# Ends and starts of stages in a two-layer transformer kernel: Pool's drain, semaphore clears, small DMAs and a two-deep output projection

**Profile.** How to read it: one execution, slowest core, us unless ns; L and a number is a source line. 1 busy time by engine, 2 the same in 40 slices (tenths; PEclk the granted TensorE clock), 3 DMA queues, 4 the chain that set the end, 5 groups by cost and what they waited for, 6 DMA issues and landing times. The chain is left out here.

```text
span 2574.3 us, 39299 instructions
## 1 busy us (share of the span) xinstructions
PE 2215.2 (86%) x12968; PEld 1404.0 (55%) x12968; DVE 1698.4 (66%) x2697; ACT 1275.8 (50%) x2451; POOL 871.4 (34%) x1055
## 2 busy tenths in 40 slices
PE   3886999999999999986799779972899999999991
PEld 1673233333333333325577546642788888888880
DVE  4784878778777878844688668863455555555555
ACT  1231477666767767773223244421455555555452
POOL 3344223221230311200655422444344434444340
PEclk8896799999999999998899889985999999999995
DMA  4359503150413400002000100013453433444326
GB/s 169 98 156 182 88 2 47 23 68 2 67 15 55 48 21 3 2 1 70 33 0 0 32 1 1 33 38 139 144 173 130 149 128 128 161 160 138 126 73 206
DMA packets 126575, 200.16 MB, mean 78 GB/s; under 512 B 13696, under 2 KB 98688, under 8 KB 124992
## 3 DMA queue, kind: packets, MB, share of 16 engines
q1 hardware_dynamic: 109696, 141.45, 16.6%
q0 software_dynamic: 15600, 52.25, 10.7%
q10 hardware_dynamic: 1104, 4.20, 1.2%
HBM read 150.97 MB, written 46.88 MB: 77 GB/s over the span
## 5 line engine op out<-in xcount | busy, mean ns | idle before, releaser
L905 DVE TENSOR_REDUCE tile_max<-p_m 128x2 f32<-128x1024 f32 (+3 forms) x640 | 651.4, 1060 | 150.1 <-PE p_m L767 78.7
L867 ACT ACTIVATE probs<-p_s 128x512 f32<-128x512 f32 (+3 forms) x1280 | 597.3, 534 | 247.9 <-PE p_s L776 243.0
L2061 PE MATMUL p_up<-f_xT,f_w 128*128 128x512 f32 (+1 forms) x2304 | 463.2, 350 | 8.2 <-POOL f_w L2224 8.2
L2061 PEld LDWEIGHTS p_up<-f_xT,f_w 128*128 128x128 f32 x2304 | 368.3, 189 | 58.8 <-issue 8.6
L714 POOL TENSOR_SCALAR_AFFINE_SELECT probs<-probs 128x128 f32<-128x128 f32 x512 | 145.7, 294 | 724.2 <-ACT probs L867 715.5
L763 PE MATMUL p_m<-ka,qa 96*128 96x512 bf16 (+3 forms) x1280 | 363.9, 367 | 29.5 <-PEq L330 17.4
L776 PE MATMUL p_s<-qa,ka 99*128 99x512 bf16 (+3 forms) x1280 | 353.8, 353 | 19.6 <-DMA qa<-max_scr 8.3
L2224 POOL TENSOR_TENSOR f_w<-f_raw,f_w 128x1024 fp32r<-128x1024 f32 x96 | 231.6, 2416 | 408.0 <-ACT f_w L2113 408.0
L790 PE MATMUL p_o<-probs,va 128*32 128x512 f32 (+3 forms) x2560 | 302.4, 544 | 0.3 <-POOL probs L714 0.3
L2076 PE MATMUL p_y<-f_w,f_hidden 128*128 128x256 f32 x1872 | 256.3, 283 | 28.9 <-DVE f_hidden L2178 14.6
L2076 PEld LDWEIGHTS p_y<-f_w,f_hidden 128*128 128x128 f32 x1872 | 237.7, 188 | 50.9 <-issue 31.7
(11 more groups left out here) (251 smaller groups left out, 2579.5 us busy)
## 6 DMA issues: line engine op xcount, KB each, us to landing
f_raw<-in_W1a SPq DMA_DIRECT2D x24, 1024.0 KB, 6.1
f_raw<-in_W1b SPq DMA_DIRECT2D x24, 1024.0 KB, 8.5
f_raw<-in_W SPq DMA_DIRECT2D x24, 1024.0 KB, 11.2
qk_scr<-parts SPq DMA_DIRECT2D x48, 256.0 KB, 2.5
qa<-qk_scr POOLq DMA_DIRECT2D x42, 256.0 KB, 15.4
ka<-qk_scr POOLq DMA_DIRECT2D x42, 256.0 KB, 17.2
v_scr<-wqkv_raw SPq DMA_DIRECT2D x32, 256.0 KB, 3.3
g_ys<-y_rows SPq DMA_DIRECT2D x16, 512.0 KB, 8.8
```

What stands on the lines that cost most here:

```text
L867: nc.scalar.activation(probs[:, (buf * UNITS + n) % NPROBS, h, lo:CH], p_s[:, s_bank(("exp", HG * n + h), buf), lo:CH], ACT.Exp, scale=DH ...
L905: nc.vector.tensor_reduce(out=tile_max[:, 2 * hp:2 * hp + 2, i, bank], in_=p_m[:, at_bank, :, 0:width], op=ALU.max, axis=AX.X).then_inc(ma ...
L2061: last = nc.tensor.matmul(p_up[:, f % 2, ab, 0:size], w1[:, wh, ab * KT + kt, f * P:(f + 1) * P], xT[:, t % 2, xh, kt, 0:size], start=(kt, ...
```

**Old kernel.**

| what | us |
|---|---|
| median of the runs | 2572.04 |
| the profiled execution, its own time | 2576.07 |
| its span in the trace | 2574.3 |
| TensorE busy | 2215.2 (86%) |
| VectorE busy | 1698.4 (66%) |
| ScalarE busy | 1275.8 (50%) |
| Pool busy | 871.4 (34%) |
| attention: last instruction (VectorE) ends | 1166.00 |
| output projection: first instruction (ScalarE), first load (SP) | 1171.05, 1172.09 |
| output projection: last instruction (VectorE) ends | 1227.61 |
| top-1 experts: first instruction (VectorE), first load (SP) | 1227.92, 1228.81 |
| layer 1: Pool has the inverse deviation ready | 1473.98 |
| layer 1: last instruction (VectorE) ends | 1785.79 |
| layer 1: the ten stores of zeros, issue of the first to end of the last issue | 1769.62 to 1786.73 |
| routed experts: last VectorE instruction ends | 2518.52 |

**Computes.**

```python
x = x + ga * L0_attn(layernorm(x) * (1 + ca) + sa)      # 16 heads of 16; ends in out @ W_o.T
x = x + gb * L0_ffn(layernorm(x) * (1 + cb) + sb)       # x + expert_w[argmax(x @ gate_w.T)] @ x
x = x + ga1 * L1_attn(layernorm(x) * (1 + ca1) + sa1)   # silu(u) * mix(silu(v)), @ o_w.T, + residual
x = x + gb1 * L1_ffn(layernorm(x) * (1 + cb1) + sb1)    # sum over the top 2 of 8 experts: (silu(a) * b) @ W2
# x: 2 x 2048 x 256 float32; the modulation vectors come from two small products
```

**Patch.** In three stages whose Pool issues DMAs (attention, layer 1, routed experts) the block ends without Pool's drain. The semaphores of a stage are cleared by SP in the next stage, behind its first loads. In layer 1 the zero stores are split between the queues of SP and ScalarE, and VectorE's copy of the token numbers, which waits for the last of twelve loads, moves from the start of its stream to the first routing group. The output projection has two buffers for `still`, `aT` and both PSUM tiles, transposes one chunk ahead, and is unrolled. The weights of the top-1 experts are loaded and split inside the output projection.

```diff
+def clear_last_stage(sp):
+    for sem in Mem.cleared:
+        sp.sem_clear(sem)
 def end_stage(nc):
-    for sem in Mem.of_stage:
-        nc.sync.sem_clear(sem)
     for sem in Mem.cleared:
         nc.release_semaphore(sem)
     Mem.of_stage, Mem.cleared = [], Mem.of_stage
```

```diff
 # attention, layer 1, routed experts
-        with nc.Block() as block:
+        with nc.Block(no_gpsimd_drain=True) as block:
 # output projection
-        still = m.sb("o_still", [P, TPC, D])
-        aT = m.sb("o_aT", [P, KT, CH])
+        still = m.sb("o_still", [P, 2, TPC, D])
+        aT = m.sb("o_aT", [P, 2, KT, CH])
-        p_t = m.ps("o_pt", [P, KT, CH])
-        p_o = m.ps("o_po", [P, TPC, D])
+        p_t = m.ps("o_pt", [P, 2, KT, CH])
+        p_o = m.ps("o_po", [P, 2, TPC, D])
+                sp.dma_start(ew.raw_gate[:, :, :], a["gateT"].rearrange("(k p) n -> p k n", p=P)).then_inc(e_loaded, 16)
+                sp.dma_start(ew.iota[:, :], a["iota8"]).then_inc(e_loaded, 16)
+                sp.dma_start(ew.raw[:, :, :], a["expertT"].rearrange("(k p) n -> p k n", p=P)).then_inc(e_loaded, 16)
+                clear_last_stage(sp)
+                # Pool: gate and four banks, rest = raw - rounded
+                # ScalarE:
+                keep(0)
+                keep(1)
+                for i in range(NCH):
+                    copy(i)
+                    if i + 2 < NCH:
+                        keep(i + 2)
+                    if i == NCH - BANKS - 1:
+                        act.wait_ge(e_loaded, 16 * E_LOADS)
+                        nc.scalar.activation(ew.gate[:, HI, :, :], ew.raw_gate[:, :, :], ACT.Copy).then_inc(e_high, 1)
+                    if NCH - BANKS - 1 <= i < NCH - 1:
+                        round_bank(i - (NCH - BANKS - 1))
+                # TensorE:
+                turn(0)
+                pe.wait_ge(w_loaded, 16)
+                for i in range(NCH):
+                    if i + 1 < NCH:
+                        turn(i + 1)
                     pe.wait_ge(aT_ready, i + 1)
-                    if not first(i):
-                        pe.wait_ge(scaled, i)
+                    if i >= 2:
+                        pe.wait_ge(scaled, i - 1)
 # layer 1
+        def zero_tails(engine, experts, part):
+            engine.wait_ge(tails_ready, 1)
+            engine.dma_start(k.x_slots[E1 * REGION + part * HT:E1 * REGION + (part + 1) * HT, :].rearrange("(p u) d -> p (u d)", p=P),
+                             zeros).then_inc(tails_zeroed, 16)
+            for e in experts:
+                at_row = engine.value_load(k.tails[0:1, e:e + 1], min_val=0, max_val=NSLOT - ST)
+                engine.dma_start(k.x_slots[bass.ds(at_row, HT), :].rearrange("(p u) d -> p (u d)", p=P), zeros).then_inc(tails_zeroed, 16)
+                clear_last_stage(sp)
-                for e in range(E1 + 1):
-...
+                zero_tails(sp, range(E1 // 2), 0)
                 sp.wait_ge(tails_zeroed, 16 * (E1 + 2))
+                zero_tails(act, range(E1 // 2, E1), 1)
                     if g == 0:
                         dve.wait_ge(route_loaded, 16 * ROUTE_LOADS)
+                        c_own.add(nc.vector.tensor_copy(row_ids[:, :, 0], token_no))
-                dve.wait_ge(route_loaded, 16 * ROUTE_LOADS)
-                c_own.add(nc.vector.tensor_copy(row_ids[:, :, 0], token_no))
```

More of the change, by code:

```diff
@@ L959, in _, with __init__, bank, output_projection @@
                 divide(NS - 1, CPS - 1, 0)
-def output_projection(nc, a, k):
+class ExpertWeights:
+    def __init__(self, nc, m):
+        self.raw, self.raw_gate = m.sb("c_raw", [P, KT, E0 * D]), m.sb("c_raw_gate", [P, KT, E0])
+        self.w = m.sb("w_expert", [P, 2, KT, E0 * D], F32R)
+        self.gate = m.sb("w_gate0", [P, 2, KT, E0], F32R)
+        self.iota = m.sb("iota_e", [P, E0])
+    def bank(self, x, bank):
+        return x[:, :, bank * CH:(bank + 1) * CH]
+BANKS = E0 * D // CH
+def output_projection(nc, a, k, ew):
     with ExitStack() as stack:
@@ L976, in output_projection, with rows_of @@
         scaled, x1_ready = m.sem("o_scaled"), m.sem("o_x1_ready")
+        e_loaded, e_high, e_ready = m.sem("o_e_loaded"), m.sem("o_e_high"), m.sem("o_e_ready")
+        E_LOADS = 3
+        def rows_of(i):
+            return slice(i * TPC, (i + 1) * TPC)
         with nc.Block() as block:
@@ L979, in _, with load @@
             def _(sp):
-                def load(i, par):
-                    sp.dma_start(xin[:, par, :, :],
-                                 a["x"][at(i, CH, CH), :].rearrange("(u p) d -> p u d", p=P)).then_inc(x_loaded[par], 16)
+                def load(i):
+                    sp.dma_start(xin[:, i % 2, :, :],
+                                 a["x"][i * CH:(i + 1) * CH, :].rearrange("(u p) d -> p u d", p=P)).then_inc(x_loaded[i % 2], 16)
                 sp.dma_start(w[:, :, :], a["woT"].rearrange("(k p) n -> p k n", p=P)).then_inc(w_loaded, 16)
-                load(0, 0)
@@ L986, in _ @@
[L986 to L990, removed]
+                load(0)
+                load(1)
+                sp.dma_start(ew.raw_gate[:, :, :], a["gateT"].rearrange("(k p) n -> p k n", p=P)).then_inc(e_loaded, 16)
+                sp.dma_start(ew.iota[:, :], a["iota8"]).then_inc(e_loaded, 16)
+                sp.dma_start(ew.raw[:, :, :], a["expertT"].rearrange("(k p) n -> p k n", p=P)).then_inc(e_loaded, 16)
@@ new lines, in _ @@
+                clear_last_stage(sp)
+                for i in range(2, NCH):
+                    sp.wait_ge(x1_ready, i - 1)
+                    load(i)
+                sp.wait_ge(e_loaded, 16 * E_LOADS)
+            @block.gpsimd
+            def _(pool):
+                pool.wait_ge(e_high, 1)
+                nc.gpsimd.tensor_tensor(ew.gate[:, LO, :, :], ew.raw_gate[:, :, :], ew.gate[:, HI, :, :],
+                                        ALU.subtract).then_inc(e_ready, 1)
+                for bank in range(BANKS):
+                    pool.wait_ge(e_high, bank + 2)
+                    nc.gpsimd.tensor_tensor(ew.bank(ew.w[:, LO, :, :], bank), ew.bank(ew.raw, bank), ew.bank(ew.w[:, HI, :, :], bank),
+                                            ALU.subtract).then_inc(e_ready, 1)
+                pool.wait_ge(e_ready, 1 + BANKS)
@@ L992, in _ @@
             @block.scalar
             def _(act):
-                def chunk(i):
-                    if not first(i):
-                        act.wait_ge(turned, i)
-                    nc.scalar.activation(still[:, :, :], k.x[:, at(i, TPC, TPC), :], ACT.Copy).then_inc(still_ready, 1)
-                    act.wait_ge(turned, i + 1)
-                    if not first(i):
-                        act.wait_ge(product, i)
-                    nc.scalar.activation(aT[:, :, :], p_t[:, :, :], ACT.Copy).then_inc(aT_ready, 1)
@@ L1003, in _, with keep, copy @@
-                chunk(0)
-                with act.Fori(1, NCH) as i:
-                    chunk(i)
+                def keep(i):
+                    if i >= 2:
+                        act.wait_ge(turned, i - 1)
+                    nc.scalar.activation(still[:, i % 2, :, :], k.x[:, rows_of(i), :], ACT.Copy).then_inc(still_ready, 1)
+                def copy(i):
+                    act.wait_ge(turned, i + 1)
+                    if i >= 2:
+                        act.wait_ge(product, i - 1)
+                    nc.scalar.activation(aT[:, i % 2, :, :], p_t[:, i % 2, :, :], ACT.Copy).then_inc(aT_ready, 1)
@@ new lines, in round_bank @@
+                def round_bank(bank):
+                    nc.scalar.activation(ew.bank(ew.w[:, HI, :, :], bank), ew.bank(ew.raw, bank), ACT.Copy).then_inc(e_high, 1)
+                keep(0)
[9 more added lines that the diff above has]
+                        round_bank(i - (NCH - BANKS - 1))
@@ L1007, in _, with turn @@
             @block.tensor
             def _(pe):
-                def chunk(i):
+                def turn(i):
                     pe.wait_ge(still_ready, i + 1)
+                    if i >= 2:
+                        pe.wait_ge(aT_ready, i - 1)
                     for kt in range(KT):
                         for u in range(TPC):
-                            last = nc.tensor.transpose(p_t[:, kt, u * P:(u + 1) * P], still[:, u, kt * P:(kt + 1) * P],
+                            last = nc.tensor.transpose(p_t[:, i % 2, kt, u * P:(u + 1) * P], still[:, i % 2, u, kt * P:(kt + 1) * P],
@@ L1019, in chunk @@
                     for u in range(TPC):
                         for kt in range(KT):
-                            last = nc.tensor.matmul(p_o[:, u, :], aT[:, kt, u * P:(u + 1) * P], w[:, kt, :],
+                            last = nc.tensor.matmul(p_o[:, i % 2, u, :], aT[:, i % 2, kt, u * P:(u + 1) * P], w[:, kt, :],
                                                     start=kt == 0, stop=kt == KT - 1)
                     last.then_inc(product, 1)
-                pe.wait_ge(w_loaded, 16)
-                chunk(0)
@@ L1027, in _ @@
-                with pe.Fori(1, NCH) as i:
-                    chunk(i)
```

(31 more changed lines are left out.)

**After the run.** The edit saved 1.7% of the run time.

The changed kernel takes 2527.06 us (median of four runs, 2524.06 to 2529.5), the kernel before 2571.53 us (median of the four runs beside them). The ratio is 0.9829 with an interval of 0.9812 to 0.9846: 44.5 us less. The forecast was 2537 us with a range from 2528 to 2550, so the time lies 0.9 us under the range.

The account below looks back on a forecast made before the run. Idle seams between stages and the output projection's one-chunk chain were taken as the bounds. Savings of 7.7 + 6 + 6 + 5 + 6 + 6, about 37 us, less 3, led to 2537 us, between 2528 and 2550.

Parts of the forecast that it names:

- Nothing runs beside the seams: Between stages every engine stands idle, so whatever time is cut there shortens the whole kernel.
- Attention to output projection: Without drain and clears ahead of the loads, the first multiplication starts near 1170.4 instead of 1178.07: 7.7 us saved.
- Seven periods of the output projection: In the output projection, seven chunk periods taking 41.4 us come to some 35 two deep: 6 us saved.
- Early expert weights: Top-1 experts: with Pool's four subtractions done earlier, the first tile follows the transposition at 1237: about 6 us saved.
- Layer 1's start: VectorE waits for the table until 1479.42 though the deviation is ready at 1473.98: 5 us saved.
- Layer 1's end: Without late zero stores, drain and some forty clears, the next load comes near 1788 instead of 1793.84: 6 us saved.
- Routed experts' end: Of 13.3 us from last addition to first load, the scatters must keep about half: 6 us saved.
- 3 us off for waits that shift: Deduction of 3 us from the summed savings of about 37, for waits that shift rather than vanish.
- The way to the other side: Undrained Pool delays next stages and the deeper projection's clock drops, losing all gains: near 2578 us; slower given 0.02.
- The six terms: Savings at four seams, in the output projection and at the top-1 experts: 7.7 + 6 + 6 + 5 + 6 + 6, about 37 us.

**Why the prediction was right in its direction and short in its size.**

The main cause of the 44.5 us is silence at the ends of stages that the change takes away, together with a pipeline in the output projection that overlaps more than was forecast: in the two traces the stretches between the stages give 33.9 us and the output projection 11.3. Taken back alone, Pool's drain costs 17.6 us (2544.69 us), the two-deep output projection 11.7 (2538.76), the placement of the clears 5.7 (2532.77), the moved copy of the token numbers 7.5 (2534.55; 3.8 by its trace), and the two queues for the zero stores 1.9 (2528.99, not told apart from nothing). The early expert weights were not taken back alone; the traces give them 3.9 us.

- **Nothing runs beside the seams, so what is cut there comes off the end.** Right. The stages' bodies kept their lengths within 0.3 us, and all savings behind attention add up to 44.7 us, as the medians have it.
- **Attention to output projection, 7.7 us.** Right: 7.0, since the first product comes 5.1 us after attention and not 4.4. With the drain put back the first instruction comes 4.60 us after attention instead of 0.39.
- **Seven periods of the output projection come to 35 us, 6 us saved.** This is the step that failed most: they come to 30.1 us, and the stretch gave 11.3. The forecast added the durations 3.72 and 1.04 of TensorE's rows to 4.76 us a chunk, 33.3 for seven, and put 35 without saying what the other 1.7 are for. The steady period is 4.33 us, since neighbouring TensorE rows overlap by 0.33 and a product takes 3.62 when nothing stalls it; the first period is 5.0, and the last two products, with no transposes between them, follow at 3.5 us. One deep again, the stretch takes 50.1 us instead of 38.2.
- **Early expert weights, 6 us, since Pool's subtractions hold back the first tile's products.** Wrong in its ground, and too high: 3.9 us, and 0.2 in the rest of the stage. Pool held nothing back: the first tile's first twelve products take 5.47 us in both kernels, at half clock, and those of the last banks came after Pool was done. The wait was on ScalarE, which rounded all the weights (3.88 us) before it evicted the first transposed tile; that eviction came 3.8 us after the transposition, and now comes at once. And the products cannot follow the transposition directly, as the forecast had it: after the change 2.9 us still pass from its start to the first product, with ScalarE's copy, VectorE's rest and the gate product in between. This is read from the two traces; no run took it back alone.
- **Layer 1's start, 5 us.** Right: 5.5, of which the copy alone is 3.8; the other 1.7 come from loads that go out and land earlier, 1.1 of it by the clears that no longer stand ahead of them.
- **Layer 1's end, 6 us, since the routing chain ends at 1785.8 either way.** Wrong in its ground, and too small: 9.7 us, 9.0 against a second profile of the kernel before. The 18.8 us of VectorE's routing chain, in the profile that the forecast was read from, were a disturbance; in the other seven profiles, the kernel before included, it takes 14.1 to 14.2. It bounded nothing: in the disturbed profile SyncE's slowed stores of zeros ended last, 1.8 us behind Pool's drain, and in the undisturbed profile of before 11.95 us pass between its end and the next load, with the drain for 5.4 of them and 42 clears for 2.9, and 2.98 us pass in the changed kernel. The two queues for the zeros, which the forecast counted with, give 0.9 when taken back.
- **Routed experts' end, 6 us.** Too small: 7.8. The drain is 6.4 us of it and the clears 1.3, and these two are simply added, as the drain begins after the last scatter has landed. The forecast kept "about half" of 13.3 us for the scatters; they need 5.5.
- **3 us off for waits that shift.** They did not come back as time. Two drains shifted, 7.5 us long to the end of the output projection and 6.4 us to the combine stage, where Pool is idle anyway.
- **The way to the other side: a held-up Pool and a lower clock in the deeper projection, so that all is lost again.** Neither came. Pool's first work after attention waits for ScalarE, and the granted clock over the output projection is 0.98 against 0.95 before.

The six terms came to 36.7 us and measured 45.2, and the 3 us taken off were not lost: 11.5 us too little. The bodies of the stages gave 0.5 of that back, and the sum was itself set down 1.3 us too low, since 2572.04 - 33.7 is 2538.3 and not 2537. This is the miss of 10 us, and the time fell just under the range.

Part of the sum is left open: the parts taken back one by one, with the trace's 3.9 for the weights, give 40.6 us by the stretches and 48.3 by the medians, with 44.5 measured in one. The medians' intervals are wide enough (some 4 us each) to hold the difference, and the joint effects that were seen (the table's load behind the clears, 1.7 us) are small.

**What to carry to other kernels.**

Look at each seam for what ends last and what begins first, and write down everything in between with its own length, queue instructions too: here a drain that no busy time shows was 16 to 18 us of 2571. A drain left out comes back at the next drained block, so look there for an engine that is idle anyway. Look, too, at the order of an engine's own stream: work put ahead of a short eviction holds up everything behind it, here by 3.8 us. For an engine whose rows overlap, the sum of durations can be too long (4.76 us against a period of 4.33); take the period from two starts of a stretch in which the engine never waits. And before a chain's length carries a forecast, compare its like operations with one another: pairs that follow at 1.06 us where their neighbours follow at 0.2 are a sign of that one execution.

**What the runs showed of the hardware that was not expected.**

- Pool's drain takes 5.3 to 8.0 us at the seams here (7.97 at the end of attention, 5.38 at the end of layer 1, 6.42 at the end of the routed experts), and 0.84 us at the end of the top-1 stage, in which Pool issues no DMA. Its length goes by what Pool did since its last drain, in whatever stage: at the end of the output projection it takes 7.49 us with attention's drain left out and 0.05 with it put back. That it is the DMAs of that earlier work which make it long is argued from this pattern, not shown by a run.
- Clearing a semaphore takes SyncE 0.06 to 0.08 us each (23 in 1.3 us, 42 in 2.9, 22 in 1.8), and the other engines do not wait for it: before the change ScalarE starts the output projection at 1171.05, while the clears run from 1171.03 to 1172.05.
- In one execution of the kernel before, from 1771 to 1782 us, instructions of SyncE and waits of VectorE took 0.7 us each or twice that, register operations of 0.03 to 0.2 us among them. It came once at this size in eight profiles; its cause is open. It cost the profiled time some 0.7 us (stretch 26.83 against 26.14), as the stores of zeros then ended 1.8 us behind Pool's drain, which ends last otherwise.
- The stretches at half clock in attention differ from execution to execution, from 10.2 to 27.3 us with the same code, and move the stage by 10 us. Of the three profiles above 20 us two are of the kernel before and one of a changed kernel; whether the change has a part in this is open; the seams alone make up the difference of the medians.
